# Statistics of x moved to ScalarE, and five turns of x ahead of the second counting block

## The diff under test

ScalarE computes sums and squared deviations of x from x itself, with the accumulator of its activations, before it does anything for the first count; VectorE's `x_stats` is gone. The high parts of `stage_k` and `stage_v` move behind ScalarE's `xr_hi` and `adj_hi_of(1)`, and GpSimd's low parts wait for the second and the fifth count instead of the first and the second. TensorE turns all five tiles ahead of `count_block(1)`, the fifth through another PSUM bank. The loop bounds of the second block are read into registers earlier on VectorE and TensorE. VectorE's first memset gives the six one-hot slots free, which TensorE's clearing matmuls did before.

```diff
-    take([("xrT", i) for i in range(T)], (0, 1, 2, 3))
+    take([("xrT", i) for i in range(T)], (0, 1, 2, 3, 4))
...
-            pool.wait_ge(counted, 1)
+            pool.wait_ge(counted, 2)
             split_stage(stage_k)
-            pool.wait_ge(counted, 2)
+            pool.wait_ge(counted, T)
             split_stage(stage_v)
-            pool.wait_ge(counted, T)
             split_stage(stage_q)
...
             act.activation(root_eps[:, :], ln_eps[:, :], ACT.Sqrt)
-            split_stage(stage_k)
-            split_stage(stage_v)
+            act.wait_ge(x_loaded, 32)
+            for i in range(T):
+                ins = act.activation(xm[:, i, :], h[:, i, :], ACT.Identity, accum_out=x_sum[:, i:i + 1])
+            link(ins)
+            link(act.activation(x_minus_mean[:, :], x_sum[:, :], ACT.Copy, scale=-1.0 / D))
+            for i in range(T):
+                ins = act.activation(xm[:, i, :], h[:, i, :], ACT.Square, bias=x_minus_mean[:, i:i + 1],
+                                     accum_out=x_sq[:, i:i + 1])
+            ins.then_inc(var_ready, T)
+            act.wait_ge(var_ready, T)
+            act.activation(ln_std[:, 0:T], x_sq[:, :], ACT.Sqrt, scale=1.0 / D, bias=ln_eps[:, :])\
+               .then_inc(std_ready, T)
+            act.activation(xr_norm[:, 0, :], x_sq[:, :], ACT.Sqrt).then_inc(xr_norm_ready, 1)
             adj_hi_of(0)
-            act.wait_ge(var_ready, T)
-            act.activation(ln_std[:, 0:T], mean_var[:, 0:T, 1], ACT.Sqrt, bias=ln_eps[:, :]).then_inc(std_ready, T)
-            act.activation(xr_norm[:, 0, :], mean_var[:, 0:T, 1], ACT.Sqrt, scale=float(D)).then_inc(xr_norm_ready, 1)
...
             xr_hi(4, 1)
+            split_stage(stage_k)
             adj_hi_of(1)
+            split_stage(stage_v)
...
-            dve.memset(edge[:, :, EC:EC + OHR - 1], -2.0)
+            dve.memset(edge[:, :, EC:EC + OHR - 1], -2.0).then_inc(slots_free, OHR)
...
-            onehot_loop(0)
-            dve.wait_ge(x_loaded, 32)
-            for i in range(T):
-                x_stats(i)
+            onehot_loop(0, chunk_range(dve, 0))
             adj_lo_of(0)
+            chunks = chunk_range(dve, 1)
             ln_rstd_of(0, T - 1)
...
-            onehot_loop(1)
+            onehot_loop(1, chunks)
...
-                if b == 0:
-                    ins.then_inc(slots_free, OHR)
...
             count_block(0)
-            turn_xr(0)
-            turn_xr(1)
-            count_block(1)
-            for i in range(2, T):
+            chunks = chunk_range(pe, 1)
+            for i in range(T):
+                if i == T - 1:
+                    pe.wait_ge(adj_split, 1)
                 turn_xr(i)
+            count_block(1, chunks)
             pe.wait_ge(stage_split, stage_k + 1)
             k_job(0)
```

More of the change, by code:

```diff
@@ L282, in gps_kernel @@
         xr_norm = sb("xr_norm", [TP, 2, T])
+        x_sum = sb("x_sum", [TP, T])
+        x_minus_mean = sb("x_minus_mean", [TP, T])
+        x_sq = sb("x_sq", [TP, T])
         xr_apply = sb("xr_apply", [TP, 4, T])
@@ L1023, in root_d_over @@
                     ins.then_inc(done, 1)
-            def x_stats(i):
-                ln_stats(ln_index(0, i), h[:, i, :])
-            dve.memset(edge[:, :, EC:EC + OHR - 1], -2.0)
+            dve.memset(edge[:, :, EC:EC + OHR - 1], -2.0).then_inc(slots_free, OHR)
             dve.wait_ge(edges_loaded, 32)
@@ L1057, in _, with onehot_loop @@
             dve.reg_mov(built, 0)
-            def onehot_loop(b):
-                with dve.Fori(*chunk_range(dve, b), OHR) as c:
+            def onehot_loop(b, chunks):
+                with dve.Fori(*chunks, OHR) as c:
                     so_far = dve.snap(built)
@@ L1110, in _ @@
             link(dve.reciprocal(xr_apply[:, 0, :], xr_norm[:, 1, :]))
-            link(dve.scalar_tensor_tensor(out=xr_apply[:, 1, :], in0=mean_var[:, 0:T, 0], scalar=-1.0,
+            link(dve.scalar_tensor_tensor(out=xr_apply[:, 1, :], in0=x_minus_mean[:, :], scalar=1.0,
                                           in1=ln_rstd[:, 0:T], op0=ALU.mult, op1=ALU.mult))
@@ L1120, in _ @@
             adj_lo_of(1)
-            onehot_loop(2)
+            onehot_loop(2, chunk_range(dve, 2))
             dve.wait_ge(mem_loaded, 32)
@@ L1124, in _ @@
             adj_lo_of(2)
-            onehot_loop(3)
+            onehot_loop(3, chunk_range(dve, 3))
             k_sum_of(0)
@@ L1128, in _ @@
             adj_lo_of(3)
-            onehot_loop(4)
+            onehot_loop(4, chunk_range(dve, 4))
             k_sum_of(1)
@@ L1446, in _, with count_block @@
             pe.wait_ge(const_ready, 4)
-            def count_block(b):
-                chunks = chunk_range(pe, b)
+            def count_block(b, chunks=None):
+                if chunks is None:
+                    chunks = chunk_range(pe, b)
                 if b >= 2:
```

## The program it belongs to

```python
def _layernorm(x, axis=-1, eps=1e-05):
    m = jnp.mean(x, axis=axis, keepdims=True)
    v = jnp.var(x, axis=axis, keepdims=True)
    return (x - m) / jnp.sqrt(v + eps)
...
    xn = _layernorm(x, axis=-1)                # x: 625 x 512
    x = x + gnn(xn, edge_index, ...) + mix(xn[None], ...)[0]
    x = x + ffn(_layernorm(x, axis=-1)[None], ...)[0]
# mix, its beginning:
        xn = _rmsnorm_seq(x, norm_w)           # x / norm of the row * norm_w * sqrt(512)
        qkv = xn @ w_qkv
# gnn: msg = h[src]; s = segment_sum(msg, dst); agg = s / max(count, 1)
```

## Baseline

| what | time |
|---|---|
| median of 3 runs | 1939.07 us (1937.36 to 1940.43) |
| profiled execution | 1941.65 us, its span 1939.8 us |
| TensorE busy | 1899.0 us (98% of the span) |
| VectorE, ScalarE, GpSimd busy | 1566.9, 591.2, 726.7 us |
| first one-hot on VectorE | 8.96 us, after TensorE's clearing matmuls |
| five statistics on VectorE | 17.22 to 21.30 us |
| column scales done on VectorE | 24.03 us |
| low part of stage_k on GpSimd | from 18.59 us, 4.51 us |
| low part of stage_v on GpSimd | from 36.11 us, 4.54 us |
| xr_lo of tiles 2 to 4 on VectorE | from 38.66 us, 2.65 us |

### Profiler output for the unedited kernel

One profiled execution on the slowest core, in us unless ns is written; L12 is line 12 of the kernel. 1 busy time (PEld: TensorE's weight loads), 2 busy tenths in 40 slices (PEclk: granted clock), 3 DMA queues, 4 the chain that ended last, 5 costly groups with the idle time before them and its releaser, 6 DMA issues.

```text
span 1939.8 us, 28973 instructions
## 1 busy us (share of the span) xinstructions
PE 1899.0 (98%) x8737; PEld 1529.7 (79%) x8737; DVE 1566.9 (81%) x2072; ACT 591.2 (30%) x679; POOL 726.7 (37%) x331
## 2 busy tenths in 40 slices
PE   6999989999999999999999999999999999999999
PEld 6887777777777777777777777777777777777777
DVE  7665778988888888888888888888888888888886
ACT  3242236232322322232322322323222323232321
POOL 2025444433333333333333333333333333333330
PEclk8999989999999999999999999999999999999999
DMA  5021211322222222222222222222222222222211
GB/s 170 23 57 37 82 44 53 99 83 79 82 80 83 79 86 86 77 85 86 86 86 86 79 83 79 83 78 84 86 84 78 86 86 86 86 85 77 85 56 48
DMA packets 46926, 153.46 MB, mean 79 GB/s; under 512 B 5505, under 2 KB 5630, under 8 KB 46517
## 3 DMA queue, kind: packets, MB, share of 16 engines
q1 hardware_dynamic: 46900, 153.13, 24.2%
HBM read 151.83 MB, written 1.28 MB: 79 GB/s over the span
## 4 chain that ended last, share of the span: by engine, by line
PE 93%; DVE 3%; ACT 1%; issue 1%; DMA 1%; POOL 0%; DVEq 0%; SPq 0%; ACTq 0%
PE psum L1406 30%; PE psum L1405 29%; PE psum L1407 29%; PE psum L1466 2%; PE psum L1620 2%; DMA xm<-x 1%; PE psum L1427 1%; DVE bn L1002 0%; DVE h L1266 0%; DVE h L1269 0%; DVE h L1255 0%; DVE work L1272 0%; DVE h L1012 0%; DVE h L1323 0%; ACT h L944 0%
## 5 line engine op out<-in xcount | busy, mean ns | idle before, releaser
L1353 DVE SCALAR_TENSOR_TENSOR h<-psum,attn,h 125x512 f32<-125x512 f32 x819 | 605.8, 747 | 234.5 <-PE psum L1407 224.1
L1405 PE MATMUL psum<-w_hi,r_hi 128*125 128x512 f32 x1606 | 635.6, 396 | 4.2 <-DVE h L1353 2.7
L1406 PE MATMUL psum<-w_hi,r_lo 128*125 128x512 f32 x1606 | 636.9, 397 | 0.0
L1407 PE MATMUL psum<-w_lo,r_hi 128*125 128x512 f32 x1606 | 635.7, 396 | 0.0
L668 POOL TENSOR_TENSOR t_all<-raw 128x1024 f32<-128x1024 f32 x126 | 304.2, 2414 | 793.3 <-DVE unit_lo L977 670.4
L1405 PEld LDWEIGHTS psum<-w_hi,r_hi 128*125 128x125 f32 x1606 | 299.4, 186 | 82.1 <-DVE h L1353 3.6
L1406 PEld LDWEIGHTS psum<-w_hi,r_lo 128*125 128x125 f32 x1606 | 298.6, 186 | 75.3
L1407 PEld LDWEIGHTS psum<-w_lo,r_hi 128*125 128x125 f32 x1606 | 298.4, 186 | 74.9
L1406 PE MATMUL psum<-unit_hi,r_lo 128*125 128x512 f32 x882 | 350.3, 397 | 0.0
L1405 PE MATMUL psum<-unit_hi,r_hi 128*125 128x512 f32 x882 | 349.5, 396 | 0.0
L1407 PE MATMUL psum<-unit_lo,r_hi 128*125 128x512 f32 x882 | 348.0, 395 | 0.0
(11 more groups left out here) (199 smaller groups left out, 1249.7 us busy)
## 6 DMA issues: line engine op xcount, KB each, us to landing
raw<-L_ffn_value_weight SPq DMA_DIRECT2D x252, 512.0 KB, 3.7
raw<-L_mix_w_qkv SPq DMA_DIRECT2D x3, 1024.0 KB, 12.8
raw<-L_gnn_Wr_t SPq DMA_DIRECT2D x3, 1024.0 KB, 12.7
raw<-L_gnn_Wl_t SPq DMA_DIRECT2D x3, 1024.0 KB, 6.6
raw<-L_ffn_value_weight SPq DMA_DIRECT2D x2, 1024.0 KB, 4.7
xm<-x SPq DMA_DIRECT2D x1, 1250.0 KB
h<-x SPq DMA_DIRECT2D x1, 1120.0 KB
out<-xm SPq DMA_DIRECT2D x5, 224.0 KB
```

The lines of the kernel that those rows point to most:

```text
L1353: dve.scalar_tensor_tensor(out=h[:, t, :], in0=bank_at(PAIR_BANK[name])[0:TP, :], scalar=weight(p, kind, t), in1=h[:, t, :], op0=ALU.mult, ...
L1405: pe.matmul(dest, lhs[0], rhs[0], start=start, stop=False, **more)
L1406: pe.matmul(dest, lhs[1], rhs[0], start=False, stop=False, **more)
L1407: return pe.matmul(dest, lhs[0], rhs[1], start=False, stop=stop, **more)
```

## Measured

New time over old: 0.9967, so close to no change.

The changed kernel takes 1933.6 us (median of 10 runs, 1931.95 to 1935.83), the kernel before in the same comparison 1939.24 us (10 runs, 1936.86 to 1940.43). The ratio is 0.9967 with a 95% interval of 0.9959 to 0.9975: 5.6 us faster, outside the range of the prediction.

The account below looks back on a forecast made before the run. The prediction took the order of three engines around TensorE to bound the first 80 us and TensorE's work the rest. Terms of +0.2, +1.0 and +1.0 us, about 2 us slower, gave 1941.0 us, range 1937.5 to 1944.5.

Parts of the forecast that it names:

- I take a shift at the value projections as a shift of the end.: Behind 80 us: TensorE's own work starts what follows, one DMA wait included, so the end shifts as the value projections do.
- About 2 us lost at the value projections.: Start of the value projections: the summed forecast shift, +0.2 +1.0 +1.0 us, about 2 us later, within 0.2% of the whole.
- The three terms +0.2, +1.0 and +1.0: First k_job at 40.6 instead of 40.40; its matmuls after longer idling, 1 us; stage_v's low half ending at 80.9, 1 us.
- Statistics by ScalarE, some 7.5 us from 10.5 us on.: Before the first count: ScalarE's ten passes of 0.63 us, accumulator readings and two roots take 7.5 us, starting at 10.5.
- The forecast end of 18.5: ScalarE's statistics of x were to end near 18.5 us, close behind the end of the first block.
- its slow case of 1943.5: Late x and register loads delay the scales; stage_k's split ends near 42.2: 1943.5 us in all; chance of slower 0.20.
- First turn 1.5 us earlier.: TensorE's first turn, at 24.93 us before, was to come about 1.5 us earlier.
- Second block ends near 36.0 us.: Five turns and the second block, fed by VectorE at 0.46 us a chunk, end near 36.0 us, as before.
- +1.0 us for the longer idle stretch.: At k_job: TensorE idles about 4.6 us beforehand, and matmuls partly at half rate (0.52 against 0.33 us) add 1 us.
- +1.0 us for the late low part of stage_v.: Ahead of the value projections: GpSimd's split waits for the fifth count at 76.39 and ends at 80.9: 1 us more.

## Afterwards

### Why the prediction was wrong

The main cause of the 5.6 us is none of the things that the change was argued about. Its three new tiles push the unit tiles, which hold the split weights that TensorE reads in the loop over the experts, 96 bytes further on in every partition, and there TensorE's matmuls follow one another more closely: 25.067 us a turn instead of 25.173, 6.4 us over sixty turns. The kernel before with these three tiles declared and used by nothing took 1934.77 us against 1940.2 (ratio 0.9969, 0.9957 to 0.9982); the whole change with the tiles put where they move nothing took 1939.95 us (0.9999, 0.9990 to 1.0009). With 96 unused bytes in front of the unit tiles a turn took 25.067 us, with the same bytes behind them, in front of the sums alone, 25.173. Why the matmuls are closer there stays open.

Step by step:

- **"I take a shift at the value projections as a shift of the end."** This is the step that failed. It gave the work behind 80 us no term of its own, as no instruction there was changed, and the three new tiles no term at all. Both profiles together show the failure: 0.01 us of difference at the first value projection, 1.53 us at a matmul early in the loop, 7.9 us at the same matmul sixty turns later.
- **About 2 us lost at the value projections.** Measured there: 0.01 us at the first and 0.2 us at the high part of the last tile. (The forecast counted from 79.89, a line of the chain; the instruction itself begins at 79.73.) That this part brings no gain at the end held: with the new tiles put where they move nothing the ratio is 0.9999. The three terms +0.2, +1.0 and +1.0 measured -2.0, +0.7 and +1.3 (the last one from the clearing matmuls of the third block to the first projection). Their sum is 0.0 and not 2: the start of the first `k_job` was mis-sized by 2.2 us, while the two other errors, of 0.3 us, cancel.
- **Statistics by ScalarE, some 7.5 us from 10.5 us on.** They took 7.6 us, 9.36 to 16.94 us; x had landed 1.1 us earlier than estimated, and they were done before the first count was. (The forecast end of 18.5 does not follow from its own terms, which give 18.0; nor does its slow case of 1943.5, where 42.2 instead of 40.4 and the two other terms give 1942.9.)
- **First turn 1.5 us earlier.** It came 2.75 us earlier. Of the difference 0.76 us is one small instruction that had been held up by GpSimd (0.93 us before, 0.17 after, below); with GpSimd's split moved away it runs unhindered.
- **Second block ends near 36.0 us.** It ended at 33.74 us. TensorE ran the five turns at 1.2 GHz but was at full clock when the counting began, at 26.5 us, and not only from its middle on as before. The granted clock from 27 to 34 us was 0.69 before and 1.00 after. The first `k_job` so came 2.0 us earlier and not 0.2 later. The size of this term was wrong, its mechanism (a wait of 4.67 us for GpSimd in place of one of 2.87 for the split of x) as forecast.
- **+1.0 us for the longer idle stretch.** From the first `k_job` to the clearing matmuls of the third block it takes 5.97 us against 5.26: 0.7 us.
- **+1.0 us for the late low part of stage_v.** TensorE waited 1.17 us. By the end of the value projections 1.5 us were lost; with that split alone put back behind the second count the stretch took 17.83 us, as in the kernel before, instead of 19.35.

Of the profiled pair's 8.1 us, 1.53 stand ahead of the loop, and they can't be credited to the change. Short pieces at 1.2 GHz, each worth about 1.5 us, fall in one execution and not in another: fifteen runs of the kernel before had a mean granted clock of 0.990 to 0.993, those at 0.993 spans of 1937.4 to 1937.6 us and those at 0.991 of 1938.4 to 1940.3. The kernel before with 64 unused bytes in it, which has the same instructions in the same order, came to that matmul early in the loop at 397.39 us, the kernel before at 399.56. One of the pieces may belong to the place of the tiles: of eight profiled kernels the four with the unit tiles 96 bytes further on all have it (granted clock 0.97 from 340 to 400 us), the other four do not (1.00). It would take 1.5 us back from the turns' 6.4, where the medians show 5.6. With one profile of each kernel this is not shown.

### What to carry to other kernels

A new tile, however small, moves every tile that is declared behind it, and a long loop can feel that: before a gain or loss of some tenths of a per cent is credited to an edit, compare the length of one turn of the loops that were not edited, and repeat the edit with its new tiles at the end of memory, or the tiles without the edit. Where work is taken off the chain early, look at what the moved work will be waited for next: here two splits, moved out of the way, came back as waits of 4.7 us and 1.2 us, and the gain of 2.75 us at the first turn was used up.

### What the runs showed of the hardware

The time of back-to-back matmuls depends on where the tiles lie. With TensorE busy throughout and at 2.4 GHz (granted clock 1.00) the same 42 matmuls of a turn took 9.820, 9.711 or 9.736 us as the unit tiles lay 0, 96 or 64 bytes further on, and within a kernel the sixty turns agreed to about a nanosecond. At 64 bytes, where arriving weights and sums moved too, 0.084 us came back in the other 66 matmuls, and the turn was as long as at 0. What the delayed ones (0.25 to 0.27 us apart instead of 0.23) wait for, the traces don't show; the profile names no wait there.

The second thing is a held-up instruction. Timeline of VectorE, kernel before, two small instructions in a row (five elements each):

```profile
22.19 0.93 DVE L1107 SCALAR_TENSOR_TENSOR xr_norm<-xr_norm,ln_rstd 125x5 f32<-125x5 f32 x1
23.16 0.17 DVE L1109 TENSOR_SCALAR xr_norm<-xr_norm 125x5 f32<-125x5 f32 x1
```

Timeline of GpSimd, kernel before:

```profile
18.59 4.51 POOL L590 TENSOR_TENSOR w_lo<-raw,w_hi 128x2048 fp32r<-128x2048 f32 x1 [14.20 <-PE psum L1474]
```

The first one ends at 23.12 us, 0.02 us after GpSimd's split. The other four profiled kernels that have the instructions of the kernel before show the same: the split ends between 22.90 and 23.24 us, and the instruction, 0.75 to 1.09 us long, ends 0.02 us behind it. In the three with the instructions of the change, with GpSimd idle, it takes 0.16 or 0.17 us. The Trainium skill, SBUF — State Buffer, section "Who interferes with whom", says that a VectorE instruction with two SBUF inputs contends with a GpSimd instruction that reads SBUF; the trace agrees, 0.93 us against 0.17.
